# Re-timing the weight-sum units inside the QKV projection of an attention + expert layer

### What does this kernel compute?

```python
xn = _layernorm(x)
# attention
qkv = einsum('bnc,dc->bnd', xn, qkv_w) + qkv_b          # 3 x 16 heads x 64
attn = softmax(einsum('bhqd,bhkd->bhqk', q, k) * HEAD_DIM ** -0.5)
out = einsum('bhqk,bhkd->bhqd', attn, v)                # heads put side by side
a = einsum('bnc,dc->bnd', out, proj_w) + proj_b
# two experts
_, idx = top_k(xn[:, 0, :] @ Wr + br, 2)
h = gelu(einsum('bsd,bkde->bkse', xn, W1[idx]) + b1[idx])
f = sum(einsum('bkse,bkef->bksf', h, W2[idx]) + b2[idx], axis=1) / 2
x + a + f
```

### Which lines change?

`UNIT_AT[k]` is the tile after which a unit's first split runs on ScalarE (VectorE one tile later, with the sums). Before, the split of the sums followed two and three tiles later, and the gather of the next unit at three tiles after `UNIT_AT` of the unit before. Now the split of the sums has its own list `SUMS_AT`, and the fetch its own list `GATHER_AT`; the tiles are chosen anew. Once the query weights have been used for the last time (88 tiles done), their memory (offset 0) holds a second set of `win`, `woa` and `wos`; the 13 units from `PAIRED` = 7 on alternate between the two sets, and the fetch of unit k then waits for unit k-2 in place of unit k-1. As the second set lies where the heads' K and Q are loaded for the attention, the first such loads wait for all unit stores and are issued at the tenth tile of the last chunk in place of the seventh. The stages behind are not touched. Left out of the diff below: the semaphores, the same re-indexing of buffers in the split functions, and the final waits.

```diff
--- before.py
+++ after.py
@@ -61,9 +61,14 @@
 
 ROUTE_AT = 19
 
-UNIT_AT = [35, 41, 47, 53, 59, 65, 82, 88, 94] + [99 + 5 * j for j in range(11)]
+UNIT_AT = [35, 43, 52, 60, 66, 83, 91, 95, 99, 105, 109, 115, 121, 125, 131, 137, 141, 144, 147, 150]
+SUMS_AT = [39, 46, 55, 63, 69, 87, 94, 98, 102, 109, 112, 118, 125, 128, 134, 141, 144, 147, 150, 152]
 NU = len(UNIT_AT)
-APART = [n >= 99 for n in UNIT_AT]
+PAIRED = 7
+GATHER_AT = [33, 41, 48, 57, 65, 82, 89, 90, 96, 100, 104, 111, 114, 120, 127, 130, 136, 142, 145, 148]
+APART = [k >= PAIRED for k in range(NU)]
+OTHER = [k >= PAIRED and (k - PAIRED) % 2 == 0 for k in range(NU)]
+NTH = [OTHER[:k].count(OTHER[k]) for k in range(NU)]
 SHIFTED = (1, 3)
 
 NQD = 40
@@ -196,9 +201,9 @@
         ones0 = sb("ones0", 156, [128, 128], F32)
         idni = sb("idni", 156.5, [128, 1, 128], I32)
         idn = sb("idn", 157, [128, 1, 128], F32)
-        win = [sb(f"win{i}", 184 + 4 * i, [128, 2, 512], F32) for i in range(2)]
-        woa = [sb(f"woa{i}", o, [128, 3, 4, 2, 128], BF) for i, o in enumerate((192, 24))]
-        wos = sb("wos", 192, [128, 4, 4, 2, 128], BF)
+        win = [[sb(f"win{s}{i}", o + 4 * i, [128, 2, 512], F32) for i in range(2)] for s, o in enumerate((184, 0))]
+        woa = [sb(f"woa{i}", o, [128, 3, 4, 2, 128], BF) for i, o in enumerate((192, 16))]
+        wos = [sb(f"wos{i}", o, [128, 4, 4, 2, 128], BF) for i, o in enumerate((192, 8))]
         tx = sb("tx", 184, [128, 4, 512], F32)
         txh = sb("txh", 192, [128, 4, 512], BF)
         txl = sb("txl", 196, [128, 4, 512], BF)
...
@@ -642,31 +647,33 @@
             def unit_hi_a(k):
                 for j in range(2):
                     if k < 16:
-                        scalar.wait_ge(s_win[j], 16 * (k + 1))
+                        scalar.wait_ge(s_win[OTHER[k]][j], 16 * (NTH[k] + 1))
                     else:
-                        scalar.wait_ge(s_wpl[j], 16 * (k - 15))
+                        scalar.wait_ge(s_wpl[OTHER[k]][j], 16 * ((k - 16) // 2 + 1))
                 if k == 0:
                     scalar.wait_ge(s_xst, 64)
-                if k == 6:
+                if k == 5:
                     scalar.wait_ge(s_xst, 128)
                 if k >= 1:
                     scalar.wait_ge(s_esa, 16 * k)
                     if not APART[k]:
-                        scalar.wait_ge(s_ess, 16 * k)
+                        scalar.wait_ge(s_ess[0], 16 * k)
                 dst = woa[APART[k]]
-                scalar.activation(out=out_of(dst, 0, 1, 0), in_=four(win[0], 0, 1), func=AF.Identity,
+                src = win[OTHER[k]]
+                scalar.activation(out=out_of(dst, 0, 1, 0), in_=four(src[0], 0, 1), func=AF.Identity,
                                   scale=u_scale(k)).then_inc(s_uh, 1)
-                scalar.activation(out=out_of(dst, 1, 3, 0), in_=four(win[1], 0, 2), func=AF.Identity,
+                scalar.activation(out=out_of(dst, 1, 3, 0), in_=four(src[1], 0, 2), func=AF.Identity,
                                   scale=u_scale(k)).then_inc(s_uh, 1)
 
             def unit_hi_s(k):
                 scalar.wait_ge(s_us, 4 * k + 4)
-                if k >= 1:
-                    scalar.wait_ge(s_ess, 16 * k)
-                if not APART[k]:
+                if APART[k]:
+                    scalar.wait_ge(s_ess[OTHER[k]], 16 * NTH[k])
+                else:
                     scalar.wait_ge(s_esa, 16 * k + 16)
                 for j in range(2):
-                    scalar.activation(out=out_of(wos, 2 * j, 2 * j + 2, 0), in_=four(win[j], 0, 2),
+                    scalar.activation(out=out_of(wos[OTHER[k]], 2 * j, 2 * j + 2, 0),
+                                      in_=four(win[OTHER[k]][j], 0, 2),
                                       func=AF.Identity, scale=u_scale(k)).then_inc(s_uh, 1)
 
             def x_hi(c, name):
...
@@ -761,17 +768,20 @@
                     for at, name in ((1, "t3"), (4, "t1"), (7, "t2"), (8, "t4")):
                         if r == at:
                             x_hi(c, name)
+                if n + 1 in SUMS_AT and SUMS_AT.index(n + 1) < NU - 1:
+                    unit_hi_s(SUMS_AT.index(n + 1))
                 if n in UNIT_AT:
                     unit_hi_a(UNIT_AT.index(n))
-                if n - 2 in UNIT_AT:
-                    unit_hi_s(UNIT_AT.index(n - 2))
+                if n == SUMS_AT[NU - 1]:
+                    unit_hi_s(NU - 1)
 
             def exps(i):
                 h = head_of(i)
                 if i == 0:
                     scalar.wait_ge(s_nsh, 1)
                     scalar.wait_ge(s_esa, 16 * NU)
-                    scalar.wait_ge(s_ess, 16 * NU)
+                    for j in range(2):
+                        scalar.wait_ge(s_ess[j], 16 * OTHER.count(j == 1))
                 scalar.wait_ge(s_S, i + 1)
                 if i >= PRING:
                     scalar.wait_ge(s_BC, (i - PRING) // G + 1)
...
@@ -1185,11 +1197,11 @@
                     for at, name in ((3, "t3"), (5, "t1"), (8, "t2"), (9, "t4")):
                         if r == at:
                             x_lo(c, name)
+                if n in SUMS_AT:
+                    unit_lo_s(SUMS_AT.index(n))
                 if n - 1 in UNIT_AT:
                     unit_lo_a(UNIT_AT.index(n - 1))
                     unit_sums(UNIT_AT.index(n - 1))
-                if n - 3 in UNIT_AT:
-                    unit_lo_s(UNIT_AT.index(n - 3))
 
             def split_lo(i):
                 vector.wait_ge(s_p32, i + 1)
@@ -1414,16 +1426,20 @@
                 src = W1 if mat in (0, 2) else W2
                 if k == 0:
                     gpsimd.wait_ge(s_txl, 4)
-                else:
+                if 1 <= k < PAIRED:
                     gpsimd.wait_ge(s_ul, 4 * k)
-                if k == 6:
+                if k == 5:
                     gpsimd.wait_ge(s_txl, 8)
+                if k == PAIRED:
+                    gpsimd.wait_ge(s_mm, 88)
+                if k > PAIRED:
+                    gpsimd.wait_ge(s_ul, 4 * (k - 1))
                 for j in range(2):
-                    gpsimd.indirect_dma_start(out=win[j][:].rearrange("p i d -> p (i d)"), out_offset=None,
+                    gpsimd.indirect_dma_start(out=win[OTHER[k]][j][:].rearrange("p i d -> p (i d)"), out_offset=None,
                                               in_=src[:],
                                               in_offset=bass.IndirectOffsetOnAxis(
                                                   ap=idxw[mat // 2][:, cj + 4 * j:cj + 4 * j + 1], axis=0)
-                                              ).then_inc(s_win[j], 16)
+                                              ).then_inc(s_win[OTHER[k]][j], 16)
 
             def gather_biases():
                 gpsimd.wait_ge(s_idx, 1)
@@ -1441,7 +1457,7 @@
                 if n == ROUTE_AT + 3:
                     gather_biases()
                 for k in range(16):
-                    if n == (UNIT_AT[k - 1] + 3 if k not in (0, 6) else UNIT_AT[k] - 2):
+                    if n == GATHER_AT[k]:
                         gather(k)
 
         @blk.sync
@@ -1471,19 +1487,19 @@
                 sync.dma_start(out=wst[w % 4][:], in_=wblk[w]).then_inc(s_wl0[w % 4], 16)
 
             def ld_wp(k):
-                sync.wait_ge(s_ul, 4 * k)
+                sync.wait_ge(s_ul, 4 * (k - 1))
                 for j in range(2):
-                    sync.dma_start(out=win[j][:].rearrange("p i d -> p (i d)"), in_=wp[k - 16 + 4 * j]
-                                   ).then_inc(s_wpl[j], 16)
+                    sync.dma_start(out=win[OTHER[k]][j][:].rearrange("p i d -> p (i d)"), in_=wp[k - 16 + 4 * j]
+                                   ).then_inc(s_wpl[OTHER[k]][j], 16)
 
             def st_unit(k, sums):
                 mat, cj = divmod(k, 4)
                 sync.wait_ge(s_ul, 4 * k + (4 if sums else 2))
-                src = wos if sums else woa[APART[k]]
+                src = wos[OTHER[k]] if sums else woa[APART[k]]
                 lo_, hi_ = (12, 28) if sums else (0, 12)
                 sync.dma_start(out=WS_s[mat, lo_:hi_, :, cj, :].rearrange("s p e -> p s e"),
                                in_=src[:].rearrange("p s r h d -> p (s r) (h d)")
-                               ).then_inc(s_ess if sums else s_esa, 16)
+                               ).then_inc(s_ess[OTHER[k]] if sums else s_esa, 16)
 
             def st_op(c, P, hi, lo, signal):
                 sync.dma_start(out=XO_s[c // 2, OP[P], :, 0], in_=hi.rearrange("p c t -> p (c t)")
@@ -1554,12 +1570,12 @@
                 if n + 7 < 24:
                     ld_w0(n + 7)
                 for k in range(16, NU):
-                    if n == UNIT_AT[k - 1] + 4:
+                    if n == GATHER_AT[k]:
                         ld_wp(k)
                 if n - 2 in UNIT_AT:
                     st_unit(UNIT_AT.index(n - 2), False)
-                if n - 4 in UNIT_AT:
-                    st_unit(UNIT_AT.index(n - 4), True)
+                if n - 1 in SUMS_AT:
```

(29 more changed lines are left out.)

### What does the profiler show before the change?

How to read it: one execution, slowest core, us unless ns; L and a number is a source line. 1 busy time by engine, 2 the same in 40 slices (tenths; PEclk the granted TensorE clock), 3 DMA queues, 4 the chain that set the end, 5 groups by cost and what they waited for, 6 DMA issues and landing times.

```text
span 3342.4 us, 66961 instructions; the slowest of 8 cores (3326.8 to 3342.4 us)
## 1 busy us (share of the span) xinstructions
PE 3227.6 (97%) x25736; PEld 1442.4 (43%) x25736; DVE 2197.5 (66%) x2397; ACT 1621.0 (48%) x1744; POOL 163.2 (5%) x141
## 2 busy tenths in 40 slices
PE   6899999888999999999999999999999999999999
PEld 2344344333444444444444444444444444444444
DVE  6456555435557878887878878787878535634463
ACT  2222222212247777777777777777777403112230
POOL 1211211111000000000000000000000000000000
PEclk9999999998999999999999999999999999999999
DMA  7476575666671021210212202121021543583342
GB/s 218 105 208 164 153 198 162 165 189 170 178 216 24 18 53 52 53 53 2 66 40 53 52 3 65 40 53 52 3 65 40 163 135 101 174 255 114 101 139 95
DMA packets 222118, 350.12 MB, mean 105 GB/s; under 512 B 27864, under 2 KB 140504, under 8 KB 215920
## 3 DMA queue, kind: packets, MB, share of 16 engines
q1 hardware_dynamic: 217072, 329.03, 35.5%
q0 software_dynamic: 4736, 16.80, 1.9%
HBM read 234.98 MB, written 110.78 MB: 103 GB/s over the span
## 4 chain that ended last, share of the span: by engine, by line
PE 80%; DMA 7%; DVE 5%; issue 3%; ACT 2%; SPq 2%; POOL 0%; DVEq 0%; ACTq 0%; POOLq 0%
PE ps_s L503 20%; PE ps_a L524 9%; PE ps_c L556 7%; PE ps_s L607 5%; PE ps_s L611 5%; PE ps_s L609 5%; PE ps_a L546 5%; PE ps_x L524 5%; PE ps_x L546 2%; DMA win<-W,idxw 2%; DMA xn<-xN 2%; PE ps_s L476 1%; PE ps_s L478 1%; PE ps_s L477 1%; DMA ST_s<-st 1%
## 5 line engine op out<-in xcount | busy, mean ns | idle before, releaser
L1196 DVE SCALAR_TENSOR_TENSOR plo<-p 128x1024 bf16<-128x1024 f32 x1024 | 1190.6, 1217 | 324.4 <-ACT p L778 323.2
L778 ACT ACTIVATE p<-ps_s,nsh 128x1024 f32<-128x1024 f32 x1024 | 1134.4, 1116 | 420.9 <-PE ps_s L503 407.8
L524 PE MATMUL ps_a<-p,vh 64*128 64x512 bf16 x2752 | 630.4, 384 | 1.7 <-issue 1.7
L524 PE MATMUL ps_x<-p,vh 64*128 64x512 bf16 x1344 | 410.4, 384 | 1.0 <-issue 1.0
L503 PE MATMUL ps_s<-qh,kh 64*128 64x512 bf16 x2048 | 400.1, 377 | 4.6 <-ACT p L778 3.4
L503 PE MATMUL ps_s<-qh,kl 64*128 64x512 bf16 x2048 | 400.9, 375 | 0.0
L503 PE MATMUL ps_s<-ql,kh 64*128 64x512 bf16 x2048 | 400.2, 375 | 0.0
L607 PE MATMUL ps_s<-op,wr 128*128 128x512 bf16 x800 | 303.2, 379 | 3.8 <-DVE qb L1263 2.8
L611 PE MATMUL ps_s<-op,wr 128*128 128x512 bf16 x800 | 303.2, 379 | 0.0
L609 PE MATMUL ps_s<-op,wr 128*128 128x512 bf16 x800 | 303.2, 379 | 0.0
L524 PEld LDWEIGHTS ps_a<-p,vh 64*128 64x128 bf16 x2752 | 196.5, 94 | 160.6 <-issue 22.9
(11 more groups left out here) (249 smaller groups left out, 4390.3 us busy)
## 6 DMA issues: line engine op xcount, KB each, us to landing
wr<-WS_s SPq DMA_DIRECT2D x280, 256.0 KB, 2.8
WS_s<-wos SPq DMA_DIRECT2D x20, 1024.0 KB, 8.2
xn<-xN SPq DMA_DIRECT2D x32, 512.0 KB, 9.1
xt<-xT SPq DMA_DIRECT2D x16, 1024.0 KB, 15.6
V_s<-vt SPq DMA_DIRECT2D x16, 1024.0 KB, 6.6
vh<-V_s SPq DMA_DIRECT2D x16, 1024.0 KB, 11.1
WS_s<-woa SPq DMA_DIRECT2D x20, 768.0 KB, 4.3
op<-XO_s SPq DMA_DIRECT2D x14, 1024.0 KB, 10.0
```

What stands on the lines that cost most here:

```text
L524: op = tensor.matmul(dst, vh[h % 2][rows, kp + 16 * j], pup[i % PRING][rows, j * 512:(j + 1) * 512, 1], start=(kp == 0 and j == 0), stop=( ...
L778: scalar.activation(out=p32[i % PRING][:], in_=ps_s[i % 2][:], func=AF.Exp, scale=0.125, bias=nsh[:, h // 2:h // 2 + 1]).then_inc(s_p32, 1)
L1196: vector.scalar_tensor_tensor(out=plo[i % PRING][:], in0=p32[i % PRING][:], scalar=PSCALE, in1=pup[i % PRING][:, :, 1], op0=ALU.mult, op1= ...
```

### How fast was the old version?

| | before |
|---|---|
| time, three runs | 3342.44, 3343.94, 3356.0 us (median 3343.94) |
| profiled execution | 3344.02 us; span of its slowest core 3342.4 us, of the others 3326.8 to 3339.2 us |
| busy share of the span | PE 97%, DVE 66%, ACT 48%, POOL 5% |
| PE busy by 100 us, from 0 to 1200 us | 73.4, 91.6, 95.4, 95.2, 97.2, 97.8, 89.0, 81.9, 86.5, 96.6, 100.0, 99.7 |
| chain of waits, by engine | PE 80%, DMA 7%, DVE 5%, issue 3%, ACT 2%, the DMA queue of SyncE 2% |
| PE's waits for POOL's squares, by stretch | 200 to 400 us 9.4; 400 to 600 us 4.9; 600 to 700 us 5.8; 700 to 800 us 9.9; 800 to 900 us 11.5 us |
| first load of a head's keys issued; first score matmul | 932.2 us; 959.7 us |

### What happened to the run time?

Faster: a run takes 1.1% less time than it did.

The changed kernel took 3311.3 us, the one before 3349.97 us (median of four executions of each). Some executions of every kernel fall into a slower state, in which one die has a lower clock, and they are left out of all ratios, intervals and means here. The ratio of after to before is 0.9891, with a 95% interval of 0.9843 to 0.9939: faster by 1.1%. In the profiled executions the slowest core went from 3342.4 to 3309.0 us, 33.4 us less.

The account below looks back on a forecast made before the run. TensorE was taken to bound the projection, not always fed, and the attention after it. Lost 48.5 us plus 14.3 us of earlier waits for squares make 62.8 us; 70% is 44 us: 3344 - 44 = 3300 us, range 3284 to 3322.

Parts of the forecast that it names:

- GpSimd's waits for the release queue squares behind them: Q, K, V projection: GpSimd stands 183.1 us for the one gather buffer, squares queued behind; TensorE waits 41.5 us for squares.
- the 183 us that the prediction quoted: Q, K, V projection: 183.1 us that GpSimd stands in its in-order stream until the unit before finishes with the gather buffer.
- Units off the LayerNorm tiles lower the wait for the normalized input: Q, K, V projection: TensorE waits 13.4 us for the input's low half; the change takes units off tiles with LayerNorm.
- 70% of the 62.8 us come back, 44 us: Q, K, V projection: of at most 62.8 us (48.5 plus 14.3), 70% returns, as input transfers and some gathers stay.
- the stretch with 458 matmuls, called undisturbed: Projection: 458 matmuls per 100 us at full granted clock, the reference by which 600 to 900 us loses 48.5 us.
- the gain passes through to the end: Attention after the projection: bound by TensorE with no arithmetic changed, so the 44 us gain reaches the kernel's end.
- The prediction's worst case: Start of attention: first heads' loads 15 us later and landing slowly, stalls of some 45 us, time about 3345 us.

### Why was the prediction right, and where its sum was off?

**The main cause.** The kernel became 1.1% faster because the later units have a second set of buffers, with each fetch issued behind the release of its buffer. With the second set on the old tiles, and the first eight fetches where they had been, the time was 0.9899 of before (0.985 to 0.995); with the whole change it was 0.989. On one and the same chip the first score matmul came at 912.1 us on the mean core with two sets on the old tiles, at 910.8 us with two sets on the new tiles, and at 954.8 us with one set on the new tiles, which was slower than before (1.0055). With one set the fetch of a unit can't start before the last unit is done with the buffer. That made squares late in two ways. The weights came late, and ScalarE, which takes its work in order, stood 216 us per core for them with evictions behind, and so with the squares of those evictions late. And GpSimd itself stood for the release with squares behind. TensorE waited for squares 36.0 us per core, after the change 1.4 us; on the slowest core before, six such waits came behind a late fetch of GpSimd (23.0 us) and three behind a late eviction alone (18.6 us).

The Trainium skill, Perfetto Trace Analysis, section Optimization Strategy, says of consistent bubbles on the engine that should be saturated that they "can mean there isn't enough SBUF/PSUM for the next tile to be allocated". By that rule the waits of 2 to 7 us that came back with the units ask for another buffer, and the runs agree: with the second set on the old tiles no wait for squares was left after 600 us on any core.

**"GpSimd's waits for the release queue squares behind them": right, and needed.** With fetches put back early in GpSimd's stream, but two sets kept, TensorE waited 23.6 us per core for squares in place of 1.4, and the attention began 16.8 us later than in a kernel on the same chip with two sets and the late fetches, which differs otherwise only in the order of the first loads (ratio to before 0.9968 in place of 0.989), although ScalarE then stood only 19.6 us for weights. With fetches issued later on the old kernel, nothing else, no gain in time is shown: mean spans of 3320.3 and 3328.6 us against 3323.0 and 3328.7 us. And the 183 us that the prediction quoted say little: four of those waits, 22.9, 22.3, 36.1 and 32.7 us, 114 us in all, had no square queued behind them, and 102 us of such waits remain after the change, when the squares are on time. The Trainium skill, Perfetto Trace Analysis, section Tensor Engine Instruction (MATMUL, LD_WEIGHTS), says that ScalarE, VectorE and GpSimd are strictly first in, first out; the trace of the kernel with early fetches agrees: a fetch stood 15.72 us for its buffer and started at 715.17 us, the two squares behind it started at 717.35 us, and TensorE stood 9.7 us.

**"Units off the LayerNorm tiles lower the wait for the normalized input": wrong.** That wait rose from 15.7 to 21.0 us per core. With the old tiles and two sets it was 14.2 us, and on the same chip 22.2 us with the new tiles and V loaded first. There the new tiles and the new early fetches together removed 8.5 us of waits for squares (8.9 to 0.4) and added 8.0 us of this one, so the attention began only 1.3 us earlier with them. But the tiles aren't shown to be the cause: with the same new tiles the wait was 5.9 us with one set and 11.0 us with early fetches, kernels in which TensorE stood 52.1 and 23.6 us for squares. In part the two waits stand in for each other, as a TensorE that isn't held up elsewhere reaches the next chunk before its input is ready. The trace of after shows two reasons, which no run tested. At the start of a chunk SyncE's queue is held up, so the third and fourth piece of the next chunk's input is issued late; and a unit still stands between LayerNorm's product and the low half, here VectorE on core 0:

```profile
716.83 4.49 DVE L993 TENSOR_TENSOR xt<-xt,bc 128x2048 f32<-128x2048 f32 x2 [15.25 <-DMA bc<-ST_s]
...
721.85 4.48 DVE L1001 TENSOR_TENSOR xt<-xt,bc 128x2048 f32<-128x2048 f32 x2
...
727.45 1.82 DVE L920 SCALAR_TENSOR_TENSOR woa<-win,woa 128x512 bf16<-128x512 f32 x2
729.37 0.69 DVE L927 TENSOR_TENSOR win<-win,win 128x512 f32<-128x512 f32 x1
...
732.96 2.28 DVE L1008 TENSOR_TENSOR xl<-xt,xh 128x2048 bf16<-128x2048 f32 x1
```

VectorE stands 15.25 us for the statistics, and then does the splits and sums of a unit (727.45 to 732.44 us) between the product and the low half, for which TensorE waited 9.1 us.

**"70% of the 62.8 us come back, 44 us": right for the stage, too much for the kernel.** The attention began 44.6 us earlier on the mean core, but the kernel took 3311.3 us and not 3300. The 62.8 us were the time lost from 600 to 900 us (48.5) and the waits for squares before that (14.3). The 70% of them came from no row, so the close hit is in part luck. The 62.8 us were also taken too small: the stretch with 458 matmuls, called undisturbed, held a wait of 2.8 us itself, and stretches without any wait after the change held 469 to 473, by which about 55 us were lost from 600 to 900 us and not 48.5 (an estimate, 300 - 1152 / 4.71).

The step that failed is "the gain passes through to the end": 7.4 us were given back behind the first score. The rest of the kernel took 2387.0 us on the mean core in place of 2379.5, and TensorE waited 5.0 us per core for V; the mean granted clock from 900 to 1000 us was 0.949, against 0.985 before. With the second head's 2 MB moved behind the first V load nothing waited for V, that clock was 0.981, and the rest took 2379.7 us. The order of loads is what can be mended, but it was the same before the change (4 MB of K and Q of two heads, then the store of the last V tiles, then the load of V), when the wait for V was 0.2 us. With two sets on the old tiles and this order it was 0.1 us, and the rest took 2381.6 us. New is that the train starts late: the first head's loads wait for the last unit's store, which the new tiles put 25.3 us ahead of the first score and the old ones 32.5 us, so the V load was issued 6.1 us behind the first score, and with the old tiles 0.3 us ahead of it. The prediction's worst case (late head loads, some 45 us of stalls) was at the right place but of the wrong size: the first head's K and Q, the loads that it named, came in time; V behind them did not.

The slowest core stood 11.5 us above the mean in place of 7.7, which takes another 3.8 us off in the profiled executions, 33.4 us in all. That part is within the spread: in the two other executions of the changed kernel it stood 11.2 and 6.9 us above the mean, and in 17 of the kernel before on another chip 6.8 to 23.1 us.

**What stays open.** How much of the wait for the normalized input falls to the held-up queue and how much to the unit in the way was not tried. Nor was the old set of tiles with two sets of buffers and V loaded first, which may be as good as the new tiles: it lacks a run. That the late store behind the new tiles causes the wait for V is read from the traces of six kernels; no run moved that store alone.

### What carries over to other kernels?

Background work that is woven into in-order streams should have its transfer land before its engine reaches it, and here that took a second buffer: moving the work around with one buffer made the kernel 0.6% slower, a second buffer with the work where it was made it 1.0% faster, of 1.1% in all. Then place each engine's waiting instruction (here the issue of a fetch) behind the point at which its condition is met, as what queues behind it inherits the wait. When the next stage's loads must wait for the background work to end, look at how late its last store is and at which transfers follow, and put the one that the next stage needs first ahead of the bulk.

### What did the runs show of the hardware?

SyncE's queue can be busy issuing one small store for 10 us when much is under way. On core 0 of the changed kernel the store of 128 KB of keys at 667.02 us took 9.51 us to issue, while the DMA engines moved 322 GB/s (busy share 1.04 from 667 to 677 us), where others of the same kind took 0.3 to 0.4 us. The kernel before had such a store too, of 13.6 to 15.5 us, on each core near 690 us.

```profile
657.24 4.00 SPq L1525 DMA_DIRECT2D KH_s<-ehi  x1
...
663.05 3.87 SPq L1500 DMA_DIRECT2D WS_s<-wos  x1
667.02 9.51 SPq L1525 DMA_DIRECT2D KH_s<-ehi  x1
676.58 0.45 SPq L1526 DMA_DIRECT2D KL_s<-elo  x1
```

ScalarE stood for the stores of K's low halves to land 37.9 us per core after the change, against 10.0 us before. A stall of TensorE can also cost beyond itself: near 712 us in the kernel before, right after it had stood 7.1 us, its matmuls started every 0.43 us for some 4 us, against 0.216 us ahead of the stall. The granted clock from 712 to 716 us was 0.50, the lower level, 1.2 GHz; from 700 to 704 us and from 716 to 720 us it was 1.00.
